# The loads and stores of the split weight pieces, moved from GpSimd to SyncE

**Profiler page.** The page is one execution under the profiler, slowest core; times in us unless marked ns, Lnnn a source line. Parts: engine busy times, 40 slices in busy tenths (PEclk is TensorE's granted clock), DMA queues, the critical chain, the costliest instruction groups (busy, mean ns, idle before and its releaser), DMA issues. The chain is left out here.

```text
span 1703.1 us, 29463 instructions
## 1 busy us (share of the span) xinstructions
PE 1252.7 (74%) x8806; PEld 840.0 (49%) x8806; DVE 1096.3 (64%) x3565; ACT 834.4 (49%) x1692; POOL 552.6 (32%) x682
## 2 busy tenths in 40 slices
PE   1549888988997439989901698878889743999970
PEld 0226555555664327877700254444445442788760
DVE  4647666776762656757824787768877265676772
ACT  1126544554564047757601166646655504776750
POOL 4102222221301627750773111101110062776076
PEclk9869999999998559999955599999999955999995
DMA  4814224322400117897512212222220011788752
GB/s 105 117 40 103 76 61 111 89 73 72 114 6 14 37 65 211 239 197 223 166 52 59 66 40 52 47 45 59 60 54 11 8 44 61 191 256 225 227 165 77
DMA packets 109716, 166.74 MB, mean 98 GB/s; under 512 B 27255, under 2 KB 81079, under 8 KB 106295
## 3 DMA queue, kind: packets, MB, share of 16 engines
q1 hardware_dynamic: 95548, 130.32, 27.6%
q0 software_dynamic: 14016, 34.63, 9.3%
HBM read 123.09 MB, written 41.80 MB: 97 GB/s over the span
## 5 line engine op out<-in xcount | busy, mean ns | idle before, releaser
L727 DVE CUSTOM_DVE_ANT_0 a_row_ps<-a_row_ps,a_rowbias 128x512 f32<-128x512 f32 (+3 forms) x512 | 234.9, 521 | 94.6 <-PE a_row_ps L517 84.1
L727 DVE CUSTOM_DVE_ANT_0 m_row_ps<-m_row_ps,m_rowmask 128x512 f32<-128x512 f32 (+3 forms) x512 | 234.5, 522 | 63.6 <-PE m_row_ps L517 52.4
L634 ACT ACTIVATE a_prob<-a_col_ps 128x512 f32<-128x512 f32 (+1 forms) x384 | 178.0, 528 | 96.7 <-PE a_col_ps L536 96.6
L634 ACT ACTIVATE m_prob<-m_col_ps 128x512 f32<-128x512 f32 (+1 forms) x384 | 174.2, 533 | 75.3 <-PE m_col_ps L536 64.7
L517 PE MATMUL a_row_ps<-a_ks,a_qs 128*128 128x512 bf16 (+3 forms) x512 | 112.0, 324 | 69.0 <-DVE a_rowmax L727 48.2
L517 PE MATMUL m_row_ps<-m_ks,m_qs 128*128 128x512 bf16 (+3 forms) x512 | 123.8, 327 | 51.5 <-DVE m_rowmax L727 26.8
L531 PE MATMUL a_col_ps<-a_qs,a_ks 128*128 128x512 bf16 (+3 forms) x512 | 134.5, 304 | 33.4 <-DMA a_qs<-maxima 29.2
L531 PE MATMUL m_col_ps<-m_qs,m_ks 128*128 128x512 bf16 (+3 forms) x512 | 118.5, 307 | 25.0 <-DMA m_qs<-maxima 17.5
L536 PE MATMUL a_col_ps<-a_keyhigh,identb 128*128 128x240 bf16 (+1 forms) x512 | 124.0, 257 | 0.0
L1046 POOL DMA_INDIRECT g_xg<-x_rows,g_index x92 | 99.9, 1086 | 64.4 <-DVE g_index L1412 29.7
L1046 POOL DMA_INDIRECT f_xg<-x_rows,f_index x92 | 97.5, 1060 | 66.6 <-DVE f_index L1412 29.8
(11 more groups left out here) (355 smaller groups left out, 3029.3 us busy)
## 6 DMA issues: line engine op xcount, KB each, us to landing
f_w<-w_halves SPq DMA_DIRECT2D x62, 512.0 KB, 5.1
g_w<-w_halves SPq DMA_DIRECT2D x62, 512.0 KB, 4.6
w_halves<-a_halves POOLq DMA_DIRECT2D x18, 512.0 KB, 10.9
qk_parts<-a_qkp SPq DMA_DIRECT2D x48, 128.0 KB, 2.3
qk_parts<-m_qkp SPq DMA_DIRECT2D x48, 128.0 KB, 2.3
y_rows<-f_yrow SPq DMA_DIRECT2D x23, 256.0 KB, 4.9
y_rows<-g_yrow SPq DMA_DIRECT2D x23, 256.0 KB, 4.9
a_raw<-in_whole POOLq DMA_DIRECT2D x18, 256.0 KB, 11.4
```

What stands on the lines that cost most here:

```text
L634: nc.scalar.activation(prob[PBUF[h]][:, SEQ * i:SEQ * i + width], col_ps[i][:, 0:width], ACT.Exp).then_inc(s["exp_done"], 1)
L727: ins = nc.vector.tensor_tensor_reduce(row_ps[i][:, col:col + width], row_ps[i][:, col:col + width], bias, 1.0, MASK, ALU.add, ALU.max, ro ...
```

**Timings so far.**

| what | value |
|---|---|
| median of 3 runs | 1700.97 us (1697.44 to 1712.1) |
| profiled execution, its own time | 1704.91 us |
| its span | 1703.1 us |
| mean granted PE clock | 0.867 |
| busy: PE, DVE, ACT, POOL | 1252.7, 1096.3, 834.4, 552.6 us |
| 150 to 450 us (first attention), busy: PE, DVE, ACT, POOL | 258.02, 206.52, 158.07, 73.71 us |
| `a_raw<-in_whole`, 18 x 256 KB, issued by GpSimd, median to landing | 11.4 us |
| `w_halves<-a_halves`, 18 x 512 KB, issued by GpSimd, median to landing | 10.9 us |

**Reference program.**

```python
# x: (8, 512, 128); 16 heads of 8; 8 experts, top 2, and a shared one, hidden 512
x = x + attn_a(layernorm(x), Wq, bq, ..., rel_emb)   # causal, relative bias
x = x + ffn(layernorm(x), gate_w, ..., w1, w2, ws1, ws2)
x = x + attn_b(layernorm(x), Wq, bq, ...)            # causal
x = x + ffn(layernorm(x), gate_w, ..., w1, w2, ws1, ws2)

def ffn(x):                                          # x: (4096, 128)
    top_w, top_i = lax.top_k(x @ gate_w + gate_b, 2)
    combine = one-hot of top_i weighted by softmax(top_w)
    out = sum over e of combine[:, e] * (gelu(x @ w1[e] + b1[e]) @ w2[e] + b2[e])
    return out + gelu(x @ ws1 + bs1) @ ws2 + bs2
```

**Change tried.** SyncE issues the loads and the stores of the pieces, in three fixed places of its step (`next_weights`), each store before the load that reuses the tile, and it waits for the store to land before it issues the load. One tile `pair` holds both halves: the piece is loaded into `pair[:, 1]`, its rounded copy goes to `pair[:, 0]`, and the subtraction is done in place. GpSimd splits two pieces at the end of a step and the third at the head of its next step, before `rstd`.

```diff
-            raw, halves = c.sb("raw", [P, HID]), c.sb("halves", [P, 2, HID], F32R)
+            pair = c.sb("pair", [P, 2, HID])
...
+            def store_halves(n):
+
+                sp.wait_ge(s["raw_low"], n + 1)
+                sp.dma_start(wsplit[bass.ds(n, 1)].squeeze(0), pair[:]).then_inc(s["halves_stored"], 16)
+
+            def next_weights(n, like, j):
+
+                if whole is None or not 0 <= like < NB - 2:
+                    return
+                if not (like == 0 and j == 0):
+                    store_halves(n - 1)
+                    sp.wait_ge(s["halves_stored"], n * 16)
+                sp.dma_start(pair[:, 1], whole[bass.ds(n, 1)].squeeze(0)).then_inc(s["raw_loaded"], 16)
+
             def step(b, like, base):
                 par = like % 2
                 if 0 <= like < NB:
                     load_max(number_of(like, base, "turn_max", 1), par, 1, b * 32 + 32)
+                next_weights(b * SPLITS, like, 0)
...
                 if 0 <= like < NB - 1:
                     load_max(number_of(like, base, "turn_max", 0), 1 - par, 0, b * 32 + 48)
+                next_weights(b * SPLITS + 1, like, 1)
                 if 0 <= like + 2 < NB:
                     if like >= 0:
 
                         sp.wait_ge(s["col_full"], b * (3 * H) + 3 * H)
                     clear_max(par, 1)
                     load_half(m, par, 1)
+                next_weights(b * SPLITS + 2, like, 2)
+                if whole is not None and like == NB - 2:
+                    store_halves(2 * NE - 1)
...
         @block.gpsimd
         def _(pool):
             def step(b, like, base):
+                if whole is not None and 1 <= like < NB - 1:
+                    split_weights(b * SPLITS - 1)
...
                     if whole is not None and like >= 0:
-                        for j in range(SPLITS):
-                            split_weights(b * SPLITS + j, like == 0 and j == 0)
-
-            def split_weights(n, first):
-
-                if not first:
-                    pool.wait_ge(s["raw_low"], n)
-                pool.dma_start(raw[:], whole[bass.ds(n, 1)].squeeze(0)).then_inc(s["raw_loaded"], 16)
+                        split_weights(b * SPLITS)
+                        split_weights(b * SPLITS + 1)
+
+            def split_weights(n):
+
                 pool.wait_ge(s["raw_loaded"], n * 16 + 16)
-                if not first:
-                    pool.wait_ge(s["halves_stored"], n * 16)
                 settle(pool, passed["pool"])
-                nc.gpsimd.tensor_copy(halves[:, 0], raw[:]).then_inc(s["raw_high"], 1)
+                nc.gpsimd.tensor_copy(pair[:, 0].bitcast(F32R), pair[:, 1]).then_inc(s["raw_high"], 1)
                 pool.wait_ge(s["raw_high"], n + 1)
-                nc.gpsimd.tensor_tensor(halves[:, 1], raw[:], halves[:, 0].bitcast(F32), ALU.subtract).then_inc(s["raw_low"], 1)
-                pool.wait_ge(s["raw_low"], n + 1)
-                pool.dma_start(wsplit[bass.ds(n, 1)].squeeze(0), halves[:].bitcast(F32)).then_inc(s["halves_stored"], 16)
+                nc.gpsimd.tensor_tensor(pair[:, 1].bitcast(F32R), pair[:, 1], pair[:, 0], ALU.subtract).then_inc(s["raw_low"], 1)
```

More of the change, by code:

```diff
@@ L447, in _ @@
             sp.wait_ge(s["w_loaded"], 128)
+            if whole is not None:
+                sp.wait_ge(s["halves_stored"], 16 * 2 * NE)
         @block.gpsimd
@@ L480, in step @@
                     if whole is not None and like >= 0:
-                        for j in range(SPLITS):
-                            split_weights(b * SPLITS + j, like == 0 and j == 0)
-            def split_weights(n, first):
-                if not first:
-                    pool.wait_ge(s["raw_low"], n)
-                pool.dma_start(raw[:], whole[bass.ds(n, 1)].squeeze(0)).then_inc(s["raw_loaded"], 16)
+                        split_weights(b * SPLITS)
+                        split_weights(b * SPLITS + 1)
+            def split_weights(n):
                 pool.wait_ge(s["raw_loaded"], n * 16 + 16)
-                if not first:
-                    pool.wait_ge(s["halves_stored"], n * 16)
                 settle(pool, passed["pool"])
-                nc.gpsimd.tensor_copy(halves[:, 0], raw[:]).then_inc(s["raw_high"], 1)
+                nc.gpsimd.tensor_copy(pair[:, 0].bitcast(F32R), pair[:, 1]).then_inc(s["raw_high"], 1)
                 pool.wait_ge(s["raw_high"], n + 1)
-                nc.gpsimd.tensor_tensor(halves[:, 1], raw[:], halves[:, 0].bitcast(F32), ALU.subtract).then_inc(s["raw_low"], 1)
-                pool.wait_ge(s["raw_low"], n + 1)
-                pool.dma_start(wsplit[bass.ds(n, 1)].squeeze(0), halves[:].bitcast(F32)).then_inc(s["halves_stored"], 16)
+                nc.gpsimd.tensor_tensor(pair[:, 1].bitcast(F32R), pair[:, 1], pair[:, 0], ALU.subtract).then_inc(s["raw_low"], 1)
             run(pool, step)
-            if whole is not None:
-                pool.wait_ge(s["halves_stored"], 16 * 2 * NE)
         @block.tensor
```

**Predicted.** The prediction took DVE's wait for the reciprocal root, behind the third split, as the only critical point of the pieces. A root 1.5 us later in five steps gave +8 us; forecast 1707 us, between 1685 and 1743.

**Outcome.** The edit cost 0.72% of the run time.

The changed kernel takes 1717.49 us (median of 12 runs, 1709.89 to 1723.37), the kernel before 1703.76 us (12 runs, 1697.44 to 1712.1) on the same chips. The ratio is 1.0072, 95% interval 1.0055 to 1.0089: slower by 0.7%, and the medians are 13.7 us apart. The profiled execution took 1722.42 us, its span is 1720.7 us.

The account below looks back on a forecast made before the run.

Parts of the forecast that it names:

- off every critical path except at the root: First attention, steps 1 to 5: the pieces delay only the reciprocal root, for which DVE waits about 4.4 us a step.
- the chain it followed: SyncE and GpSimd, one step: from 275.6 us, two rounds of store 5, load 3.3, split 1.9 us, ending at 296.
- the likeliest case: First attention, five steps: the root comes 1.5 us later in each, +8 us, with 5 us for every store.
- the queue: SyncE: the second store queues behind the second spread of q and k, which may cost up to 9 us.
- +7.5 us of root wait: DVE in steps 1 to 5: the root at 297.4 us, 1.5 us later per step, written as +8 us over five.
- The last step of the sum: Whole kernel: from +8 us likeliest, between -13 and about +45, to a forecast of 1707 us.
- bring the maxima sooner: SyncE, each step: without GpSimd's slow transfers the column maxima may land up to 5 us sooner.
- the chances: Whole kernel: faster by over 1% 0.12, within 1% 0.50, slower by over 1% 0.38.
- the likeliest class: Whole kernel: time within 1% of the kernel before, chance 0.50.
- The ceiling: Root wait, steps 1 to 5: removing the delay altogether gives back only some 2.7 us a step, 13 us in all.
- The strongest way to the other side: GpSimd, third piece: freed queues let it be split before the variance is there, stall shrinks to the root itself, 1688 us.

**Why the prediction was right, and where it was not.**

**The main cause.** The kernel became slower because DVE waits longer for the reciprocal root of the next batch, which GpSimd makes only after it has split the third weight piece. That wait grew from 23.5 to 48.4 us over five steps of the first attention. With the root computed ahead of that split, and nothing else edited, the wait was gone and the changed kernel took 1664.76 us instead of 1717.49. The piece is late because SyncE's second store of a step is issued behind six transfers that spread q and k, and takes 9.9 us to land where the same store without them takes 2.8 us; the load of the third piece waits for it. With that store and load moved ahead of the spread the kernel took 1688.19 us, and the wait for the root was 13.2 us.

**Where the kernel is bound.** The prediction said that the pieces are off every critical path except at the root, which DVE waits for in steps 1 to 5. Right for the larger part: two edits that move only the third split behind the root took 24 us off the kernel before and 53 us off the changed one. Not for all of it: PE also waited 10.0 us for column maxima at the start of five steps while GpSimd's transfers were in flight with theirs, and with the root first the two ways of moving the pieces still differ by 17.4 us.

**The change leaves the split ahead of the root and ties it to SyncE's order.** Right, and the chain it followed (store, load, split, store, load, split from the landing of the maxima) is the one in the trace. It gave 20.4 us for that chain; the trace has 23.0 us, from 278.7 to 301.7 us. Its terms were off in both directions: a store lands in 2.8 us, not 5; a load until the split starts takes 2.7 to 2.8, not 3.3; a split takes 1.9 as said; and the store behind the spread takes 9.9, where the likeliest case had 5 and the prediction named the queue only as a risk. Named, priced from the maxima's store at 9 us, and then left out of the likeliest case: that is the mis-sized term, with +7.5 us of root wait for five steps where 24.9 us were measured. That step is the mildest of the five. Over all five the chain took 22.2 to 25.3 us, 14.8 us more in all than five times 20.4; with the forecast 7.5 us that makes 22.3 of the 24.9 us. The last step of the sum is also loose: it gives +8 us on the 1701 us of the kernel before, so 1709, and the forecast says 1707.

**What offset it.** The prediction let GpSimd's slow transfers, once gone, bring the maxima sooner, but only as an earlier start of that chain. The trace shows it as a gain by itself: PE's waits for the maxima at the start of five steps, 10.0 us before, fell to under 1 us. From the store of the maxima behind the first spread to the next load, 1.2 to 2.5 us a step were gained, where the prediction allowed up to 5. The measured 1717.49 us lies inside the range of 1685 to 1743 us, and the chances leaned to the right side. The range was wide enough for the late root alone, at some 1726 us. That the change stayed within 1%, the likeliest class, is in part luck: the late root alone would have been 1.5%, and a gain of about 9.5 us that the sum did not hold took it down to 0.7%.

**The ceiling was wrong.** The prediction said that removing the delay altogether can give back only some 2.7 us a step, 13 us in all, since the root itself takes 1.4 us after the variance. With the root first in the kernel before, which still let GpSimd issue everything, the time fell by 23.9 us and DVE did not wait at all. The mistake was to work the 2.7 us out for one step and take it for all five. In that step 2.7 us was near the mark, as the kernel before shows on DVE (the first line gives the variance, the second the wait for the root):

```profile
291.45 0.38 DVE L710 BATCH_NORM_AGGREGATE a_meanvar<-a_stats 128x2 f32<-128x6 f32 x4 [0.26 <-DVE a_stats L702]
...
296.17 1.12 DVE L717 TENSOR_SCALAR a_xn<-resid,a_meanvar,a_rstd 128x128 f32 x4 [2.42 <-POOL a_rstd L459]
```

DVE waited only 2.4 us here; in the other four steps it waited 5.5, 4.0, 5.6 and 5.9 us, and the prediction had the mean of about 4.4 us before it. The root's own 1.4 us after the variance cost nothing, because DVE takes the maxima of one more head in that time. So nearly all of the 4.7 us a step was the price of one instruction in the wrong place, in the kernel before already.

**The strongest way to the other side** was that the freed queues let the third piece be split before the variance is there, for 1688 us. They did not; the piece waited for a store that SyncE had queued itself. With that store and load moved ahead of the spread the split did end before the variance in one of five steps (282.4 against 284.0 us), and there DVE did not wait; in the other four 13.2 us of wait stayed. That this kernel took 1688.19 us is a coincidence with the forecast 1688, which rested on the ceiling that was too low.

**What stays open.** With the root first, the kernel in which SyncE moves the pieces is 17.4 us faster than the one in which GpSimd does. The spans of the profiled executions are 18.5 us apart, and 13.2 us of that lie before the start of the experts. PE's waits there differ by about as much: for the column maxima by 9.2 us, for the row maxima by 5.4 us. That GpSimd's transfers, in flight together with the spread, hold up the maxima's store behind it (8.6 to 9.3 us against 7.2 to 7.6) is argued from the traces side by side; no run took away the traffic alone, and none let GpSimd wait for its store before the next load, so whether the issuer or the overlap matters is not shown. The 5.3 us behind the start of the experts were not traced.

**What to carry to other kernels.**

When an engine does background work between small results that others wait for, put the small result first; its readers then no longer wait for the background work. Before you move transfers because their median is long, look at them one by one: here GpSimd's stores took 2.9 us alone and 10 to 12 us with a spread in flight. A transfer moved to another engine takes its place behind what that engine has issued before it, here from 2.8 to 9.9 us, and anything that waits for its landing waits as long. Read a stall in every step before you put a ceiling on it: one step of five had 2.4 us, the others 4.0 to 5.9. A wait of 4 us a step on an engine with 64% busy time was worth its full length here (23.5 us of wait, 23.9 us of time), so read the waits ahead of the busy shares.

**What the runs showed of the hardware.**

**A store queued behind a spread.** In the changed kernel a 512 KB store issued behind the second spread took 9.9 to 10.1 us until the next load was issued, in all six steps; issued in front of it, it took 2.7 to 2.9 us in five steps and 5.3 us in one. The Trainium skill says in "DMA: Bandwidth & Descriptors", Queues, rings and completion order, that on each DMA engine descriptors are consumed in ring order; by that rule a late store is what is to be expected, and the traces agree, with 9.9 against 2.8 us.

**The same for GpSimd's transfers.** In the kernel before, 512 KB stores issued by GpSimd took 2.9 us when no spread was in flight and 9.7 to 12.1 us when one was and a load followed at once. No run separates the spread's part from the load's.

**The clock after a wait.** TensorE's granted clock was down after the long waits for the root. In the changed kernel, after a wait of 12.3 us, the 32 matmuls of `a_out_ps` took 4.48 us; in the kernel with the root first the same group took 2.36 us. The timeline of PE in the changed kernel:

```profile
429.86 0.61 PE L531 MATMUL a_row_ps<-a_ks,a_qs 128*128 128x512 bf16 x1 [12.34 <-DVE a_rowmax L741]
430.63 0.82 PE L531 MATMUL a_row_ps<-a_ks,a_qs 128*128 128x384 bf16 x3 [0.16 <-DVE a_rowmax L741]
431.38 4.48 PE L564 MATMUL a_out_ps<-a_prob,a_vaug 128*32 128x512 f32 x32
```

and its windows around that place (us, the busy time and count of each engine, granted clock, DMA share, GB/s):

```profile
419.00:429.80 10.80, 0.00 (x0) 0.00 (x0) 1.77 (x7) 0.00 (x0) 3.10 (x4) 0.64 0.09 33
429.90:436.00 6.10, 5.94 (x38) 1.90 (x39) 4.33 (x20) 0.07 (x1) 0.00 (x0) 0.52 0.01 3
436.00:446.00 10.00, 9.89 (x84) 7.02 (x88) 6.81 (x26) 9.28 (x20) 2.13 (x2) 1.00 0.26 92
```

PE was idle for 10.8 us, then busy for 6.1 us at 0.52 of full speed, nearly the lower of its two levels, 1.2 GHz, and after that at the full 2.4 GHz. Here the group took 2.1 us longer than in the kernel with the root first. After all five waits for the root in the changed kernel (4.5 to 12.3 us on PE) it took 3.5 to 4.5 us, so 1.1 to 2.1 us more. The length of the wait does not set the price: in the kernel before the same group took 4.50 us after a wait of 4.7 us and 3.19 us after one of 5.25 us. Over the first attention PE's busy time for the same 3348 matmuls was 377.1 us with the waits and 369.6 us without, 1.5 us for each of the five.
